# Rounding two more weight groups on GpSimd, identity transposes at the start of TensorE, high parts of the first projections first

## The diff under test

ScalarE's rounding of groups 2 and 3 goes to GpSimd, between its groups 6 and 5. TensorE turns the identity six times before it turns x and five times after. The first four query/key blocks multiply the high weights first, for both halves of the block, and wait for the low weights only ahead of the last two matmuls. On VectorE the low parts of groups 4, 6 and 2 move by a place, and the first scores are masked before the low parts of groups 5 and 7. The wait for the output weights moves to the first output projection.

```diff
-            for i in (4, 6, 5, 7):
-                pool.wait_ge(w_in[i], 16)
-                nc.gpsimd.tensor_copy(w_hi[:, i, :], w_full[:, i, :]).then_inc(w_hi_vg_ready, 1)
+            for i in ROUNDED:                       # (4, 6, 2, 3, 5, 7)
+                pool.wait_ge(w_in[i], 32 if i < GROUPS else 16)
+                nc.gpsimd.tensor_copy(w_hi[:, i, :], w_full[:, i, :]).then_inc(w_hi_late_ready, 1)
...
             for f in range(LOT):
                 exps(0, f)
-                if f % 2:
-                    weights(2 + f // 2)
...
             rows(0, 0, 0)
+            low_weights(4)
             rows(0, 0, 1)
-            low_weights(4)
+            low_weights(6)
             rows(0, 0, 2)
-            low_weights(6)
+            low_weights(2)
             rows(0, 0, 3)
-            low_weights(2)
             low_weights(3)
             dve.wait_ge(causal_set, 1)
+            mask(0, 0)
             low_weights(5)
             low_weights(7)
-            mask(0, 0)
...
+                    if m == 2:
+                        pe.wait_ge(wo_in, 16)
                     if m >= 2:
                         project_out(m - 2, r - 1, g)
...
+            def project_first(f):
+                pe.wait_ge(w_hi_ready, f // 2 + 1)
+                if f >= 2:
+                    pe.wait_ge(exp_done, f - 1)
+                for low in range(2):
+                    if low:
+                        pe.wait_ge(w_ready, f // 2 + 1)
+                    for part in range(2):
+                        turned = HD if part and f >= 2 else 0
+                        x_hi, x_lo = (t[0][:, :, turned:turned + P] for t in (xt_hi, xt_lo))
+                        cols = slice(256 * part + P * (f % 2), 256 * part + P * (f % 2) + P)
+                        hi, lo = w_hi[:, f // 2, cols], w_lo[:, f // 2, cols]
+                        dst = ps_p[f % 2][:, 256 * part:256 * part + 256].rearrange("p (b t) -> p b t", b=B)
+                        for i, (lhs, rhs) in enumerate([(lo, x_hi)] if low else [(hi, x_hi), (hi, x_lo)]):
+                            last = nc.tensor.matmul(dst, lhs, rhs, start=not low and not part and i == 0, stop=low == 1,
+                                                    skip_group_check=True)
+                last.then_inc(pe_qk, 1)
+
+            def warm(count):
+                for i in range(count):
+                    nc.tensor.transpose(ps_t[:, 0:P], ident[:], ident[:])
+
             pe.wait_ge(consts, 1)
+            warm(6)
             turn_x(0)
+            warm(5)
+            pe.wait_ge(xt_ready, 1)
             for f in range(LOT):
-                pe.wait_ge(w_ready, f // 2 + 1)
-                project_qk(0, 0, 0, f)
+                project_first(f)
...
-            pe.wait_ge(wo_in, 16)
             turn_k(0, 0, 0, 0)
             scores(0, 0)
```

More of the change, by code:

```diff
@@ L267, in build @@
         filled = sem("filled")
-        w_hi_ready, w_hi_vg_ready = sem("w_hi_ready"), sem("w_hi_vg_ready")
+        w_hi_ready, w_hi_late_ready = sem("w_hi_ready"), sem("w_hi_late_ready")
         w_ready = sem("w_ready")
@@ L316, in build @@
         ROUND = tuple((g, b) for g in range(2) for b in range(B))
-        W_ORDER = (0, 1, 4, 6, 2, 3, 5, 7)
+        ROUNDED = (4, 6, 2, 3, 5, 7)
         def within(i, below):
@@ L1030, in low_weights @@
             def low_weights(i):
-                dve.wait_ge(*((w_hi_ready, i + 1) if i < GROUPS else (w_hi_vg_ready, (4, 6, 5, 7).index(i) + 1)))
+                dve.wait_ge(*((w_hi_ready, i + 1) if i < 2 else (w_hi_late_ready, ROUNDED.index(i) + 1)))
                 nc.vector.tensor_tensor(w_lo[:, i, :], w_full[:, i, :], w_hi[:, i, :].bitcast(F32), ALU.subtract).then_inc(w_ready, 1)
```

## What the kernel has to compute

```python
qkv = (x @ w_qkv).reshape(b, t, 3, H, D)
q, k, v = (qkv[:, :, 0], qkv[:, :, 1], qkv[:, :, 2])
gate = jax.nn.sigmoid((x @ w_gate).reshape(b, t, H, D))
q = jax.nn.elu(q) + 1.0
k = jax.nn.elu(k) + 1.0
# causal linear attention of q, k, v, times gate, then:
x = _layernorm(x + out.reshape(b, t, H * D) @ w_out, axis=-1)
```

## Baseline

| | |
|---|---|
| measured time | 330.11 us median (329.92 to 330.69, 3 runs) |
| the profiled execution's own time | 331.11 us, its span 329.4 us |
| TensorE busy | 306.5 us, 93% of the span |
| VectorE, ScalarE, GpSimd busy | 237.9, 198.2, 124.3 us |
| TensorE's share of the chain that ended last | 89% |
| last low part of x ready | 4.95 us (starts 4.67, takes 0.28) |
| four GpSimd casts | start 7.58 (two in 1.29 us) and 10.78 (two in 1.81 us) |

### Profiler output for the unedited kernel

One profiled execution on the slowest core, in us unless ns is written; L12 is line 12 of the kernel. 1 busy time (PEld: TensorE's weight loads), 2 busy tenths in 40 slices (PEclk: granted clock), 3 DMA queues, 4 the chain that ended last, 5 costly groups with the idle time before them and its releaser, 6 DMA issues.

```text
span 329.4 us, 14541 instructions
## 1 busy us (share of the span) xinstructions
PE 306.5 (93%) x5853; PEld 286.0 (87%) x5853; DVE 237.9 (72%) x828; ACT 198.2 (60%) x459; POOL 124.3 (38%) x181
## 2 busy tenths in 40 slices
PE   3999999999999999999999999999999889999940
PEld 3789899989999999999999999988899579999940
DVE  3866568778777877878788787799767388777740
ACT  4856755665566565755666556664569766667510
POOL 2717121323223132331323313235554246745543
PEclk9999999999999999999999999999999999999995
DMA  6999500100010010001001000001101101100000
GB/s 205 313 314 375 216 13 4 34 3 20 5 34 20 2 38 2 20 18 20 21 2 36 18 5 21 2 18 29 26 27 26 27 8 35 41 28 16 28 18 16
DMA packets 11697, 17.32 MB, mean 53 GB/s; under 512 B 1488, under 2 KB 7792, under 8 KB 11120
## 3 DMA queue, kind: packets, MB, share of 16 engines
q1 hardware_dynamic: 10096, 13.22, 12.8%
q0 software_dynamic: 1536, 3.17, 3.2%
HBM read 10.05 MB, written 6.33 MB: 50 GB/s over the span
## 4 chain that ended last, share of the span: by engine, by line
PE 89%; issue 3%; DVE 2%; POOL 2%; ACT 2%; DMA 1%; POOLq 0%; ACTq 0%; SPq 0%; DVEq 0%
PE ps_p L1260 30%; PE ps_p L1492 10%; PE ps_m L1409 9%; PE ps_o L1512 9%; PE ps_o L1326 6%; PE ps_o L1339 5%; PE ps_s L1303 4%; PE ps_t L1403 4%; PE ps_t L1315 4%; PE ps_m L1355 2%; PE ps_t L1355 2%; POOL out_dram L552 1%; PE ps_s L1254 1%; DMA w_full<-in_L_attn_w_qkv_dram 1%; DVE expo L1190 1%
## 5 line engine op out<-in xcount | busy, mean ns | idle before, releaser
L451 POOL TENSOR_TENSOR og<-num,rden 128x512 f32<-128x512 f32 x32 | 33.6, 1049 | 126.7 <-DVE num L796 126.7
L582 ACT ACTIVATE expo<-ps_p 128x512 f32<-128x512 f32 x64 | 38.4, 600 | 51.4 <-PE ps_p L1260 51.4
L769 DVE SCALAR_TENSOR_TENSOR qk<-expo,relu 128x512 f32<-128x512 f32 x64 | 44.2, 708 | 15.0 <-ACT relu L583 14.8
L1260 PE MATMUL ps_p<-xt_hi,w_hi 128*128 128x256 f32 x128 | 40.4, 316 | 2.0 <-DVE w_lo L1033 2.0
L1492 PE MATMUL ps_p<-xt_all,w_now 128*128 (+1 forms) x312 | 41.4, 277 | 0.7 <-ACT xt_all L664 0.6
L1492 PEld LDWEIGHTS ps_p<-xt_all,w_now 128*128 128x128 f32 x312 | 37.8, 192 | 1.4 <-ACT w_now L657 0.8
L583 ACT ACTIVATE relu<-ps_p 128x512 f32<-128x512 f32 x64 | 38.6, 603 | 0.0
L1260 PE MATMUL ps_p<-xt_hi,w_lo 128*128 128x256 f32 x128 | 37.1, 290 | 0.0
L1260 PE MATMUL ps_p<-xt_lo,w_hi 128*128 128x256 f32 x128 | 37.0, 289 | 0.0
L588 ACT ACTIVATE v<-ps_p 128x512 f32<-128x512 f32 x32 | 19.2, 599 | 25.1 <-PE ps_p L1260 23.2
L1260 PE MATMUL ps_p<-w_hi,xt_hi 128*128 128x256 f32 (+1 forms) x96 | 33.5, 349 | 0.3 <-ACT relu L583 0.2
(11 more groups left out here) (211 smaller groups left out, 840.4 us busy)
## 6 DMA issues: line engine op xcount, KB each, us to landing
lots<-rows_all SPq DMA_DIRECT2D x4, 1032.0 KB, 10.4
w_tab<-in_L_ffn_W_dram SPq DMA_DIRECT2D x1, 2048.0 KB, 10.8
x_in<-in_L_attn_x_dram SPq DMA_DIRECT2D x8, 128.0 KB, 3.0
w_full<-in_L_attn_w_qkv_dram SPq DMA_DIRECT2D x8, 128.0 KB, 3.2
x_res<-in_L_attn_x_dram SPq DMA_DIRECT2D x16, 64.0 KB, 1.9
w_full<-in_L_attn_w_qkv_dram SPq DMA_DIRECT2D x2, 256.0 KB, 4.5
w_full<-in_L_attn_w_gate_dram SPq DMA_DIRECT2D x2, 256.0 KB, 4.8
wo<-in_L_attn_w_out_dram SPq DMA_DIRECT2D x1, 512.0 KB, 5.6
```

Of the source, the lines that this page charges most:

```text
L451: nc.gpsimd.tensor_tensor(og[:], num[:], rden[:].broadcast_to([P, 2 * LOT, HD]), ALU.mult).then_inc(og_ready, 1)
L582: nc.scalar.activation(expo[f % 2][:], ps_p[f % 2][:], ACT.Exp)
L769: nc.vector.scalar_tensor_tensor(qk[:, LOT * g + f, :, :, :].rearrange("p a b t -> p (a b t)"), expo[f % 2][:], 1.0, relu[f % 2][:], ALU.m ...
L1260: last = nc.tensor.matmul(dst, lhs, rhs, start=(i == 0), stop=(i == 2))
```

## Measured

New time over old: 1.0064, so slower.

The changed kernel took 333.05 us (median of 11 runs, 332.0 to 333.7), the kernel before 330.34 us beside it (11 runs, 329.92 to 331.64). The ratio is 1.0064, with a 95% interval of 1.0047 to 1.0081: slower by about 2.1 us by that ratio (the two medians lie 2.7 us apart). The profiled execution took 332.39 us with a span of 330.7, 0.7 us under its median; the one before had a span of 329.4 and was 0.8 us above its median, so the two traces show only 1.3 us of the difference.

What follows compares the result with a forecast made beforehand. TensorE was taken to bound 50 to 260 us, ScalarE's emptying to pace the prologue; 1.4 us off the prologue, with the first state some 0.2 us late, nets about 1.2 us: 330.1 to 328.9, 8 in 10 between 328.2 and 329.9.

Steps and rivals of the forecast that it cites:

- the forecast gain: Whole kernel: net gain about 1.2 us, from 330.1 to 328.9 us.
- what the prologue gives TensorE should stay until the end: From 50 to 260 us TensorE is busy 207.14 of 210 us, so time gained in the prologue should last.
- a prologue 1.4 us shorter: Prologue: turning the keys starts near 13.65 rather than 15.05, a gain of 1.4 us.
- TensorE's start: First projection: with the high parts first TensorE starts near 5.0, about 0.7 us earlier.
- The earlier faster pace: Prologue matmuls: identity transposes may bring 0.28 instead of 0.41 us forward from about 10.7 us; worth little more.
- The first exponential: ScalarE in the prologue: it can start once group 1 is rounded, near 6.75 rather than 7.41.
- the two roundings taken from ScalarE: ScalarE's roundings of groups 2 and 3 stand between exponentials, 0.63 us each; both go.
- The last of ScalarE's work on the four blocks: Prologue: without the two roundings the last exponentials end near 11.5 instead of 12.4.
- its way to a slower time: VectorE beside six GpSimd casts: five delays of 0.4 us eat the 1.2 us gain and 0.8 more, 330.9 us; slower 0.06.
- the forecast 14.95: First mask of scores on VectorE: comes near 14.95, at 16.34 before.
- add the first state near 17.6: VectorE after the first mask: behind two low parts, some 0.2 us after TensorE could use the state.

## Review

### Why the prediction was wrong

It forecast 328.9 us, 1.2 us faster; the kernel became about 2.1 us slower (ratio 1.0064, 1.0047 to 1.0081).

**The main cause.** The eleven identity transposes at the start, each with its weight load, less two semaphore instructions that fell away, put 20 more instructions into TensorE's stream ahead of all later work. In the traces TensorE's instructions come in 16 KB packets, 256 at a time, and the first instruction of a block started no sooner than 1.19 us after its packet landed, in all six kernels that were traced. Where a block is used up faster than the next one comes, TensorE stops. The limit near 72 us shows it: in the changed kernel the block ahead lasted 2.35 us from its first instruction to its last, but the next packet started 1.16 us after that first instruction, took 1.39, and the next block began 1.39 after it had landed, 3.94 us in all. The kernel before needed 4.13 us there, but its block lasted 3.37. With the limits moved by 20 instructions two of them fall early in a run of wide projections, so less of that run covers the fetch: distances of 1.59 and 1.01 us between two instructions near 72 and 115 us, where the kernel before had 0.76 us just behind the first run of projections and none at the second. In the two profiled executions, followed through the 32 score masks on VectorE, that turned a lead of 0.59 us (mask 4) into a lag of 1.27 (the last mask).

The runs show it both ways. With ten transposes added to the kernel before and nothing else, it took 332.16 us, ratio 1.0054 (1.0036 to 1.0073), with the stops at the same matmuls. With the whole change but 20 instructions fewer, by leaving out ten of the transposes, it took 330.27 us, ratio 0.9999 (0.9976 to 1.0022). With the eleven replaced by two wide products, which keep TensorE busy as long, it took 330.87 us, ratio 1.0001 (0.9984 to 1.0017). The GpSimd rounding and VectorE's order alone gave 1.0006 (0.9985 to 1.0027): by themselves they show neither a slowdown nor a gain. So of the 3.3 us between the forecast change (1.2 us faster) and the measured one (2.1 us slower), about 2.1 are the moved limits; the other 1.2 are the forecast gain, which does not show in the time even with the limits back in place.

The Trainium skill says the same of the blocks: "Runtime: NRT & Kernel Launch" (Terms) has an instruction memory for each engine that is refilled in 16 KiB blocks, and "Advanced Engine Details and Errata" (ISA Cache) has 16 KB lines of 256 instructions. The traces agree: packets of 16,384 bytes, and from 20 to 220 us every stop in TensorE's wait view, in all six, lies at the first or second instruction of a block of 256, counted through TensorE's stream.

**The step that failed first: "what the prologue gives TensorE should stay until the end".** It rested on TensorE being busy 207.14 of 210 us from 50 to 260 us. In the changed kernel TensorE was as full there, 206.54 of 210 us, and still lost the lead, 0.89 us between masks 8 and 9 and 0.99 between masks 14 and 15: the step put the coming of TensorE's own instructions at nothing, and the change had altered their number.

**The step that failed second: a prologue 1.4 us shorter.** The first mask of scores on VectorE came at 15.98 instead of 16.34, 0.36 us earlier, and TensorE began to turn the keys 0.44 us earlier (14.61 instead of 15.05), not at 13.65.
- TensorE's start was right: 5.05, forecast near 5.0. The earlier faster pace came too: matmuls took 0.28 instead of 0.41 us from about 8 us on, instead of from 10.7. The granted clock stands at 1.00, its 2.4 GHz level, in the profile's rows all that time, so here only the matmuls' own times show the two paces.
- The first exponential began at 6.73, forecast 6.75, but that was luck. It was to wait for ScalarE's rounding of group 1; that began at 5.30 instead of 6.11, as its weights had landed sooner, and ended at 5.93, and the exponential then waited 0.80 us for TensorE's projection.
- Of the two roundings taken from ScalarE only one, at 9.66, had stood between exponentials; the other had begun at 12.32, behind the last of them.
- The fourth exponential was to follow without a break; it waited 0.91 us for VectorE and began at 10.99. The last of ScalarE's work on the four blocks ended at 12.08, forecast near 11.5, 12.44 before: 0.6 us of the miss.
- From there to the turn of the keys the values and gates took 2.53 us, forecast 2.15 and 2.61 before: the other 0.4 us.
- VectorE was late for two reasons. The change put the low part of group 4 (8.80 to 9.89) ahead of the second block's joining, whose relu had ended at 9.10. And five of its operations between 7.85 and 13.5 took 1.02 to 1.09 us instead of 0.69, while GpSimd cast weights. The forecast had this as its way to a slower time, five delays of 0.4 us, and left it out of the sum. The Trainium skill's "SBUF — State Buffer" (SBUF: two separate sides) describes a port pair that a VectorE operation with two SBUF inputs and a GpSimd operation that reads SBUF hold one at a time; the five rows agree, and an operation that began at 10.82, between two lots of casts, took 0.68. Which of the two reasons cost how much is not shown: no run took the casts or the order alone out of the change. With ten of the eleven transposes left out the fourth exponential did not wait for VectorE, and yet the first mask came at 15.79, far from the forecast 14.95.
- The low parts behind the first mask were to let VectorE add the first state near 17.6. It came at 18.24 and ended at 18.67, later than before (17.93 to 18.36), as two low parts now stood ahead of it.

**What stays open.** No run moved the limits by anything but identity products, or by other numbers than 6, 19 and 20 instructions. Whether the prologue's few tenths of a microsecond reach the end can't be told: the two kernels with the change and without the moved limits have intervals of about 0.2% to either side of the kernel before. What decides when a packet is asked for wasn't tried; in the kernel before it starts anywhere from 1.1 us ahead of the first instruction of the block before its own to some 1.7 us behind it, in the stretch from 45 to 230 us.

### What to carry to other kernels

In a long straight-line program like this one, adding or removing instructions on TensorE moves every later block limit. Where TensorE is the full engine, compare the same operation through both traces, and look for "issue" stops that lie multiples of 256 instructions apart, before blaming the code that changed. Filler work has a price of its own: eleven transposes cost some 2 us here, two wide products with 14 instructions fewer cost nothing that could be measured, and leaving ten of the eleven out made the first mask no later. A shift of the limits may also happen to land well. A cast moved to GpSimd is not free for VectorE: price VectorE's operations beside it at their measured longer time, and follow whether they release the engine that was to be relieved.

### What the runs showed of the hardware that was not expected

- In six traces no first instruction of a TensorE block started less than 1.19 us after its 16 KB packet landed; the packets took 0.88 to 1.59 us.
- Which limits cost time, and how much, varies between traces with the limits in the same places. The kernel before had stops ahead of instructions 449, 961 and 2753 (counted through TensorE's stream) in its profiled execution; with VectorE and GpSimd rearranged and TensorE's program the same, they stood ahead of 449, 705 and 961.
- At the limit ahead of instruction 4801 the distance was 0.00 us in the kernel before, 0.26 with the limits moved by 6 instructions, 0.53 by 19 and 1.01 by 20. These are single executions of different kernels, so they show that the shift matters, and not a law for how much: 19 and 20 differ by one instruction and 0.48 us, and 0.41 of that is the packet's own time, 0.96 against 1.37 us.
